# Layer 1's heads in four passes, a sum stage with four buffers, and an earlier first softmax

## The diff under test

Layer 1: both batches go through their heads in four passes, one for each block of 512 queries, and the projection of chunk C + 1 runs beside the pass of chunk C. Only the first chunk is projected alone. The output projection of a pass's four tiles runs two passes later, and units of both kinds share the two PSUM banks in one numbered list. Keys and values of the visits lie in one buffer each, cut into four sets for the short passes and two for the long ones. The bound on the scores is taken after each chunk, and the gate's Silu always runs on ScalarE out of PSUM.

Sum stage: four input buffers in place of two; the result is made in the input's buffer, which is loaded anew when its store is done. The two transposed feed-forward weights are loaded in four pieces each.

Front: batch 0's softmax (`sm_max_dve`, `sm_exp_act`, `sm_sum_dve`, `sm_mul_dve`) and the first 16 products of its merged weights run inside the front's last steps; the rest of batch 0's products come before batch 1's softmax is needed. The weights `w_q` and `w_k` are loaded from SyncE between the first side loads.

```diff
-PASSES = (((0, 1, 2, 3),), ((0, 1), (2,), (3,)))
+PASSES = (((0,), (1,), (2,), (3,)),) * 2
+VISITS = sorted(FIRST)
+T0 = [FIRST[P // NC, 16 * (P % NC)] for P in range(8)] + [2 * NT1]
+
+def fill_order():
+    fills = {t: [] for t in range(2 * NT1)}
+    for C in range(1, 9):
+        units = [("u", C, u) for u in range(26)] if C < 8 else []
+        halves = [("o", j, h) for P in ((C - 3,) if C < 8 else (5, 6)) if P >= 0
+                  for j in range(4 * P, 4 * P + 4) for h in range(2)]
+        items, t0, n = spread(units, halves), T0[C - 1], T0[C] - T0[C - 1]
+        for i, x in enumerate(items):
+            fills[t0 + n * i // len(items)].append(x)
+        if C < 8:
+            fills[t0 + n - 1] += [("u", C, u) for u in range(26, NU)]
+    return fills
+
+FIRST_UNITS = [(0, u) for u in range(NU)]
+NSETS = (4, 4, 2, 2)
+
+def visit_sets():
+    out, used = [], []
+    for bl, v in VISITS:
+        p, z = v // 16, v % 16 % NSETS[v // 16]
+        c0 = (512, 1024, 2048, 2048)[p] * z
+        c1 = c0 + 512 * (p + 1)
+        free = [n for n, (z1, a, b) in enumerate(used) if z1 == z or (a < c1 and c0 < b)]
+        after = FIRST[VISITS[free[-1] + 1]] if free else 0
+        out.append((z, c0, 1 + sum(z1 == z for z1, a, b in used), after))
+        used.append((z, c0, c1))
+    return {x: out[n] for n, x in enumerate(VISITS)}
...
     def p0_dve(e):
...
+            if k == NP:
+                sm_mul_dve(e, 0)
             q_hat_dve(e, j + 1)
+            if k == 10:
+                sm_max_dve(e, 0)
+            if k == 12:
+                sm_sum_dve(e, 0)
...
     def p0_pe(e):
...
+            if k == NP:
+                for n in range(16):
+                    m_pe(e, n)
...
     def a_load_sp(e, j):
-        if j >= 2:
-            e.wait_ge(a_t, j - 1)
-        e.dma_start(out=a_x[j % 2], in_=x_in[128 * j:128 * j + 128, :]).then_inc(a_xin[j % 2], 16)
+        if j >= 4:
+            e.wait_ge(a_st[j % 4], slot4(j - 4))
+        e.dma_start(out=a_x[j % 4], in_=x_in[128 * j:128 * j + 128, :]).then_inc(a_xin[j % 4], 16)
...
     def a_act(e):
...
-            if j >= 2:
-                e.wait_ge(a_st[j % 2], slot(j - 2))
-            e.activation(a_so[j % 2], a_x[j % 2], AF.Identity, bias=ln_nb2[:, j:j + 1],
+            e.wait_ge(a_xbd, j + 1)
+            e.activation(a_x[j % 4], a_x[j % 4], AF.Identity, bias=ln_nb2[:, j:j + 1],
                          scale=ln_r2[:, j:j + 1]).then_inc(a_t, 1)
...
+    def bank_free_pe(e, *item):
+        n = FILL_NO[item]
+        if n < 2:
+            return
+        kind, a, b = FILL_LIST[n - 2]
+        if kind == "u":
+            e.wait_ge(*evac(NU * a + b))
+        else:
+            e.wait_ge(o_ev, 2 * a + b + 1)
...
     def visit_sp(e, bl, v):
+        n, qs = v % NH, PASSES[bl][v // NH]
+        z, b0, count, after = SETS[bl, v]
+        if n == 0:
+            stored_sp(e, NC * bl + v // NH)
+        if after:
+            e.wait_ge(h_O, after)
...
     @block.tensor
...
-            if t < NT1:
-                for C, u in units_at(t // NST, t % NST):
-                    u_pe(e, C, u)
-            elif t < 2 * NT1:
-                for x in omm_at(t - NT1):
-                    o_mm(e, x // 16, x // 8 % 2, x % 8)
+            if t < 2 * NT1:
+                for x in FILLS[t]:
+                    fill_pe(e, *x)
```

More of the change, by code:

```diff
@@ L116, with spread, load_points @@
 FIRST = {(x[0], x[1]): t for t, x in enumerate(ATT) if x[9]}
-N_OMM = 28 * 16
-O_AT = 16
-NPRE = 6
+VISITS = sorted(FIRST)
 NU = 34
 NC = 4
+T0 = [FIRST[P // NC, 16 * (P % NC)] for P in range(8)] + [2 * NT1]
+def spread(units, halves):
+    out, n = list(units), len(units) + len(halves)
+    for i, x in enumerate(halves):
+        out.insert(n * i // max(len(halves), 1) + 1, x)
+    return out
+def fill_order():
[10 more added lines that the diff above has]
+    return fills
+FILLS = fill_order()
+FIRST_UNITS = [(0, u) for u in range(NU)]
+FILL_LIST = [("u", C, u) for C, u in FIRST_UNITS] + [x for t in range(2 * NT1) for x in FILLS[t]] + [
+    ("o", j, h) for j in range(28, 32) for h in range(2)]
+FILL_NO = {x: n for n, x in enumerate(FILL_LIST)}
+NSETS = (4, 4, 2, 2)
[5 more added lines that the diff above has]
+        c1 = c0 + 512 * (p + 1)
+        i = len(out)
+        free = [n for n, (z1, a, b) in enumerate(used) if z1 == z or (a < c1 and c0 < b)]
[3 more added lines that the diff above has]
+    return {x: out[n] for n, x in enumerate(VISITS)}
+SETS = visit_sets()
+def load_points():
+    at, points = -1, {}
+    for n, (bl, v) in enumerate(VISITS):
+        at = max(at, n - NSETS[v // 16] + 1, -1)
+        points.setdefault(max(at, -1), []).append((bl, v))
+    return points
+LOADS = load_points()
 def build():
@@ L231, in build @@
     a_xT = [m(D), m(D)]
-    a_x = [m(2 * D).bitcast(F32) for _ in range(2)]
-    a_so = [m(2 * D).bitcast(F32) for _ in range(2)]
+    a_x = [m(2 * D).bitcast(F32) for _ in range(4)]
     a_xb = [mem[:, 77824 + D * z:77824 + D * z + D] for z in range(2)]
@@ L314, in build @@
     m_ps, m_ev = sem("m_ps"), sem("m_ev")
-    a_xin, a_ps, a_t, a_s = sem2("a_xin"), sem("a_ps"), sem("a_t"), sem("a_s")
+    a_xin, a_ps, a_t, a_s = [sem(f"a_xin{i}") for i in range(4)], sem("a_ps"), sem("a_t"), sem("a_s")
     a_xbd, a_tr, a_xTd, d_tr, d_ev = [sem(n) for n in ("a_xbd", "a_tr", "a_xTd", "d_tr", "d_ev")]
-    a_st = sem2("a_st")
+    a_st = [sem(f"a_st{i}") for i in range(4)]
     w4_in, w4_st = [sem(f"w4_in{i}") for i in range(4)], sem2("w4_st")
@@ L331, in build @@
     aug_set = sem("aug_set")
-    h_in, h2_in, aug2_set = sem2("h_in"), [sem(f"h2_in{i}") for i in range(4)], sem("aug2_set")
+    h_in = [sem(f"h_in{i}") for i in range(4)]
     h_S, h_E, h_D, h_O = sem("h_S"), sem("h_E"), sem("h_D"), sem("h_O")
@@ L590, in mp_chunk, with mp_sp @@
         return mp_f[i][:, D * c:D * c + D]
[L592 to L597, removed]
+    def mp_sp(e, i):
+        for h in range(2):
+            e.dma_start(out=grp(mp_f[i], D)[:, 4 * h:4 * h + 4, :],
+                        in_=w_mp[i].rearrange("(c p) d -> p c d", p=128)[:, 4 * h:4 * h + 4, :]
+                        ).then_inc(mp_in[2 * i + h], 16)
     def mp_act(e):
@@ L827, in p0_sp @@
     def p0_sp(e):
-        for i in range(4):
-            side_sp(e, i)
+        side_sp(e, 0)
+        mp_sp(e, 0)
+        side_sp(e, 1)
+        mp_sp(e, 1)
+        side_sp(e, 2)
+        e.wait_ge(bc_out, 3)
+        cv_sp(e, -1)
+        side_sp(e, 3)
         e.wait_ge(mp_w, EC)
@@ L873, in p0_dve @@
                 x_quant_dve(e, k, 0, 4)
-            if k + 1 < NP:
+            if 0 <= k and k + 1 < NP:
                 ln_rs_dve(e, k + 1)
@@ L1030, in sm_dve @@
             rows = slice(64 * hh, 64 * hh + 64)
-            e.tensor_tensor(grp(attn[rows, :], 128)[:, :, 64 * hh:64 * hh + 64],
-                            grp(sm_sc[rows, :], HD), rep(sm_pn[rows, :], NH, HD),
+            e.tensor_tensor(grp(sm_part(attn, bl)[rows, :], 128)[:, :, 64 * hh:64 * hh + 64],
+                            grp(sm_part(sm_sc, bl)[rows, :], HD), rep(sm_part(sm_pn, bl)[rows, :], EC, HD),
                             ALU.mult).then_inc(at_set, 1)
[L1036 to L1068, removed]
+    def m_pe(e, n):
+        bl, i, half = n // 32, n % 16 // 2, n % 2
+        if n == 0:
+            e.wait_ge(cv_w, EC)
+            e.wait_ge(tr_ev, TRN["o", EC - 1] + 1)
+        if n % 32 == 0:
+            e.wait_ge(at_set, 2 * bl + 2)
+        if n < 4:
+            e.wait_ge(p0_ev, 4 * NT - 3 + n)
+        else:
+            e.wait_ge(m_ev, n - 3)
+        if n % 32 < 16:
+            e.matmul(pb[n % 4], attn[:, 1024 * bl + 128 * i:1024 * bl + 128 * i + 128],
+                     woT[:, D * i + 512 * half:D * i + 512 * half + 512],
+                     start=True, stop=True).then_inc(m_ps, 1)
+            return
+        if n % 32 == 16:
+            e.wait_ge(m_ev, n)
+        for c in range(EC):
+            mm = e.matmul(pb[n % 4], wv[:, D * c + 128 * i:D * c + 128 * i + 128],
+                          m_H[:, D * c + 512 * half:D * c + 512 * half + 512],
+                          start=(c == 0), stop=(c == EC - 1))
+        mm.then_inc(m_ps, 1)
@@ new lines, in m_act @@
+    def m_act(e, n):
+        bl, i, half = n // 32, n % 16 // 2, n % 2
+        cs = slice(512 * half, 512 * half + 512)
+        if n == 16:
+            for z in range(2):
+                e.wait_ge(xq_st[z], 256)
+        e.wait_ge(m_ps, n + 1)
+        if n % 32 < 16:
+            e.activation(m_H[:, D * i + 512 * half:D * i + 512 * half + 512], pb[n % 4],
+                         AF.Copy).then_inc(m_ev, 1)
+        else:
+            e.activation(m_T[bl][i][:, cs], pb[n % 4], AF.Copy, scale=RS2).then_inc(m_ev, 1)
@@ L1071, in a_load_sp, with sm_dve, m_all_pe, sm_m_act @@
+    def sm_dve(e):
+        sm_max_dve(e, 1)
+        sm_sum_dve(e, 1)
+        sm_mul_dve(e, 1)
+    def m_all_pe(e):
+        for n in range(16, 64):
+            m_pe(e, n)
+    def sm_m_act(e):
```

(145 more changed lines are left out.)

312 lines of the change are left out of this document (117 added, 195 removed).

## The program it belongs to

```
xn = layernorm(x)                                  # layer 0
q, k, v = xn @ normalized(w_q, w_k, w_v).T         # 16 heads of 64
attn = softmax(einsum('bnsh,bnsk->bnhk', norm(q), norm(k) / sqrt(S)))   # 64 x 64 per head
s = (xn * 0.5 + (attn applied to v) @ w_o.T * 0.5) / sqrt(0.5)
g = silu(fp4_linear(silu(fp4_linear(xn, w_gate)) * fp4_linear(xn, w_up), w_down))
x = x + s * g
xn = layernorm(x)                                  # layer 1
q, k, v = xn @ Wq.T + bq, xn @ Wk.T + bk, xn @ Wv.T + bv
o = softmax(causal(q @ k.T / sqrt(64))) @ v        # 2048 x 2048 per head
s = o @ Wo.T + bo
x = x + s * silu(xn @ sign(weight).T)
```

## Where the time went without the edit

| | before |
|---|---|
| time, median of 3 runs | 3469.3 us (3467.52 to 3471.72) |
| profiled execution, its time | 3487.05 us |
| span of its slowest core (core 1) | 3485.5 us |
| TensorE matmuls busy | 2770.8 us (79%) |
| VectorE busy | 2150.1 us (62%) |
| ScalarE busy | 1886.8 us (54%) |
| bytes moved by DMA | 410.17 MB, mean 118 GB/s |
| mean granted TensorE clock, core 1 | 0.912 |

### One profiled run, no edit

The page is one execution under the profiler, slowest core; times in us unless marked ns, Lnnn a source line. Parts: engine busy times, 40 slices in busy tenths (PEclk is TensorE's granted clock), DMA queues, the critical chain, the costliest instruction groups (busy, mean ns, idle before and its releaser), DMA issues.

```text
span 3485.5 us, 47386 instructions; the slowest of 8 cores (3441.0 to 3485.5 us)
## 1 busy us (share of the span) xinstructions
PE 2770.8 (79%) x14270; PEld 1323.7 (38%) x14270; DVE 2150.1 (62%) x3212; ACT 1886.8 (54%) x2549; POOL 297.2 (9%) x488
## 2 busy tenths in 40 slices
PE   2145566668556799999999998799899999878897
PEld 1122233333223344444444444344344444333332
DVE  6588899985345378777887778435334434354334
ACT  5466677674434324444444444310377777788874
POOL 0000011110000000000000000222111111100000
PEclk9977777878788999999999999899999999899877
DMA  6322244441554411222212222633333332588664
GB/s 198 123 97 97 97 167 168 149 165 65 191 197 168 159 35 57 73 70 73 69 57 73 70 73 66 224 103 113 88 90 73 92 84 60 131 244 203 152 152 138
DMA packets 255676, 410.17 MB, mean 118 GB/s; under 512 B 158012, under 2 KB 160060, under 8 KB 254022
## 3 DMA queue, kind: packets, MB, share of 16 engines
q1 hardware_dynamic: 210630, 253.49, 25.3%
q0 software_dynamic: 42688, 145.26, 11.7%
q10 hardware_dynamic: 2112, 8.39, 0.8%
HBM read 261.71 MB, written 145.23 MB: 117 GB/s over the span
## 4 chain that ended last, share of the span: by engine, by line
PE 52%; issue 18%; ACT 11%; DVE 10%; DMA 9%; DVEq 0%; SPq 0%; ACTq 0%; POOL 0%; POOLq 0%
PE ps_u L1283 7%; PE ps_o L1290 7%; PE ps_s L1305 7%; PE ps_s L1662 6%; PE ps_u L1490 6%; PE ps_o L1676 5%; PE ps_u L1502 5%; DMA mem<-x_in 4%; ACT mem L1687 3%; DVE mem L379 3%; PE ps_u L1771 2%; PE ps_s L477 2%; DVE mem L377 1%; DMA mem<-w_o 1%; DMA mem<-w_v 1%
## 5 line engine op out<-in xcount | busy, mean ns | idle before, releaser
L1687 ACT ACTIVATE mem<-ps_s 128x1024 bf16<-128x1024 f32 (+2 forms) x640 | 549.1, 894 | 203.2 <-PE ps_s L1662 193.8
L477 PE MATMUL ps_s<-identb_sb,mem 128*128 128x128 bf16 x2016 | 182.9, 248 | 313.7 <-ACT mem L507 179.8
L1662 PE MATMUL ps_s<-mem 65*128 65x512 bf16 (+3 forms) x1280 | 357.5, 362 | 78.5 <-ACT mem L1687 72.4
L1676 PE MATMUL ps_o<-mem 128*128 128x512 bf16 (+3 forms) x1280 | 358.0, 362 | 15.7 <-DVE mem L1694 14.7
L1283 PE MATMUL ps_u<-mem 128*128 128x512 bf16 (+1 forms) x1536 | 339.3, 364 | 2.8 <-DMA mem<-xqT 2.8
L1305 PE MATMUL ps_s<-mem 128*128 128x512 bf16 x1408 | 340.2, 385 | 0.0
L1290 PE MATMUL ps_o<-mem 128*128 128x512 bf16 (+1 forms) x1536 | 335.9, 362 | 0.0
L1378 ACT ACTIVATE mem<-ps_u 128x512 f32<-128x512 f32 x192 | 107.8, 562 | 381.9 <-PE ps_u L1283 240.1
L477 PEld LDWEIGHTS ps_s<-identb_sb,mem 128*128 128x128 bf16 x2016 | 152.1, 112 | 364.6 <-issue 343.9
L1490 PE MATMUL ps_u<-mem 128*128 128x512 bf16 x1024 | 237.9, 386 | 17.7 <-DVE mem L1514 17.7
L1416 DVE TENSOR_TENSOR mem<-mem,ps_o 128x512 f32<-128x512 f32 x192 | 123.2, 642 | 208.1 <-PE ps_o L1290 118.0
(11 more groups left out here) (183 smaller groups left out, 4112.4 us busy)
## 6 DMA issues: line engine op xcount, KB each, us to landing
mem<-x_in SPq DMA_DIRECT2D x64, 512.0 KB, 4.2
mem<-x_in SPq DMA_DIRECT2D x16, 1024.0 KB, 6.5
s_tm<-mem POOLq DMA_DIRECT2D x32, 512.0 KB, 4.0
mem<-s_tm SPq DMA_DIRECT2D x32, 512.0 KB, 5.9
x<-mem POOLq DMA_DIRECT2D x32, 512.0 KB, 7.4
g<-mem POOLq DMA_DIRECT2D x32, 512.0 KB, 2.9
mem<-x SPq DMA_DIRECT2D x32, 512.0 KB, 5.3
out<-mem POOLq DMA_DIRECT2D x32, 512.0 KB, 5.4
```

The source lines that it names most:

```text
L477: mm = e.transpose(ps[:, 128 * b:128 * b + 128], x[:, 128 * b:128 * b + 128], identb)
L1662: mm = e.matmul(ps_s[t % 2][:, off:off + w], kt[z][:, 128 * jb:128 * jb + 128], qt[z][:, q0:q0 + w], start=True, stop=True)
L1676: mm = e.matmul(ps_o[m4 % 2][:, q0 - 512 * q4:q0 - 512 * q4 + w], vt[z][:, 128 * jb:128 * jb + 128], PT[t % 3][:, off:off + w], start=(jb ...
L1687: e.activation(PT[t % 3][:, 0:tot], ps_s[t % 2][:, 0:tot], AF.Exp, scale=0.125).then_inc(h_E, 1)
```

## On the chip

New time over old: 0.9597, so faster.

The changed kernel takes 3334.8 us against 3471.72 us of the kernel before on the same chip: a ratio of 0.9597, 95% interval 0.9581 to 0.9614. On this chip some executions show a lower granted clock on one die and are some per cent longer; they are left out of every comparison here.

A forecast was written before the change was run, and what follows sets the result against it. TensorE was taken as the bound from layer 1's projections on. Gains of 25 us (front), 80 us (sum stage) and 80 us (layer 1) summed to 185 us, giving 3285 us, in a range of 3210 to 3375.

The forecast's parts named there:

- The front: Around the first softmax: batch 0's softmax and sixteen products move into earlier gaps, batch 1's softmax hides behind products; gain 25 us.
- the sum stage: Sum stage: four buffers allow four loads under way, so half of ScalarE's 159.2 us wait for input tiles goes; gain 80 us.
- layer 1: From the projections on: projection units and output projection spread over all heads, TensorE the bound, 1131 us against 1211; gain 80 us.
- 4912 at 479 per 100 us take 1025 us: Layer 1's heads after the change: 4912 matmuls run at the rate seen beside batch 0's heads, taking 1025 us.
- batch 0's heads: Layer 1 before the change: 2320 matmuls beside batch 0's heads were put at 484 us.
- The kernel before: Layer 1 before the change: 142 units alone, the matmuls beside batch 0 and batch 1, and the tail made 1211 us.
- the stretch of the 142 units: Start of layer 1 before the change: 142 units alone, 1136 matmuls, were put at 249 us.
- a slip in the sum: Layer 1 before the change: 1664 matmuls beside batch 1's heads at about 385 per 100 us were put at 432 us.
- The way to the other side: Layer 1's visits: 128 short ones instead of 64 each wait 1.6 us for loads, losing 205 us: 3490 us; slower: 0.06.

## Review

### Why the prediction was right and wrong

**The main cause.** The kernel became faster because of what stands ahead of the feed-forward stage: with the new order of the front's loads alone it took 3410.8 us (a single run) instead of 3470.9, with the new sum stage alone 3412.3 us, and with front and sum stage together, layer 1 left as it was, 3334.5 us, as fast as the whole change (3334.8 us). The four passes of layer 1, the largest part of the diff, gave 3 us by these runs, within their noise, and 8 us by the median core of the two traces.

**Direction and total: right, by errors that largely cancel.** 185 us of gain were forecast and 137 measured. The front was put about 50 us too low, the sum stage about 20 us and layer 1 over 70 us too high. That the total came out near is luck.

**The sum stage: the mechanism right, the size too large.** Half of ScalarE's 159.2 us of waiting for input tiles was to go, 80 us in all, since four loads can be under way though a buffer is free only when its result is stored. The wait fell by 60 us, the stage by 64 us in the trace, and the kernel by 59 us when this part ran alone. What was not foreseen is the share of the weight loads: with four buffers, but each of the two 5.6 MB weights loaded whole, the kernel took 3431 us, so that the loading in quarters is worth 16 to 19 of the 59 us. Beside a whole load the store that frees a buffer took 22 us to land, and the next tile was asked for only then. The Trainium skill, Perfetto Trace Analysis, section DMA Optimizations, says that splitting DMAs into smaller chunks may allow some to start sooner, and that where the DMA engines are generally idle the overall task may complete sooner. Here the stage became shorter with DMA busy for 0.59 of it, and the longest wait for a tile fell from 21.5 to 9.0 us.

**The front: a term left out.** The prediction counted only the softmax and the products that moved (25 us; 17 to 18 measured). It had no term for the reordered loads, and so put them at nothing. They gave 60 us. An exchange of two lines gave 52 us by itself (3421.3 us): the pieces of `w_v` and `w_o` are asked for ahead of the side load instead of behind it. The full diff makes this exchange, though the description of the change names only the loads of `w_q` and `w_k`; whether those bring the other 8 us is not shown. SyncE's program issues in order, the side load waits for VectorE to free a buffer, and behind it stood the pieces for which ScalarE waited 44.5 and 20.4 us. VectorE then waited 29.4 us for ScalarE's square roots. The rows to see this were in the trace of the kernel before; the prediction looked at the front only around the softmax.

**Layer 1: the step that failed** is "4912 at 479 per 100 us take 1025 us", the time of the matmuls beside the heads. The passes took 1133.4 us, that is 433 matmuls per 100 us. The rate came from one good window of batch 0's heads, where units and steps were mixed evenly, 130 units over 320 steps of all lengths; and over the whole of those heads the kernel before made only 2320 matmuls in 501 us, 463 per 100 us, at which 4912 take 1061 us, 36 us more than forecast. In the new order each pass but the last gets 34 to 42 items (a unit, or half a tile of the output projection, of eight matmuls each), though the passes have 32, 64, 96 and 128 steps, and the last gets 16 for its 128. The long passes, in which ScalarE has most to do, have least filler to hide behind, and the filler comes in lumps of eight matmuls, 1.73 us, in which ScalarE runs dry while the bare steps leave TensorE waiting for it. For the output projection the lumps are new: the kernel before issued it one or two matmuls to a step. Of the 108 us that the passes took beyond the forecast, the last pass has 42 (640 matmuls at 479 per 100 us are 134 us; it took 175.5) and batch 0's fourth pass 26 (848 are 177 us; it took 203.3). TensorE's idle time among the heads was 88.9 us before and 91.8 us after.

With the same items cut into single matmuls and spread evenly, the last pass took 150.3 us and the kernel 3301.6 us, some 30 us below the changed kernel. So the grain is shown to be one cause: all passes together took 1091.2 us, 42 of the 108 us less. For the other 66 us no run separates the causes. The last pass is then near ScalarE's own work, 136.4 us busy, so that the uneven share of items would be the next to try; that was not run.

**The kernel before** was put too low as well: 1211 us were worked out for its layer 1, and its own trace shows 1277. Of these 66 us, 35 lie in the stretch of the 142 units (284 us against 249), where TensorE once waited 13.1 us for VectorE to empty a PSUM bank, VectorE 14.7 us for a store of queries, and GpSimd issued that store only behind four fills of a buffer of 1.8 us each. The same wait stands in the changed kernel (18.7 us; there GpSimd first waits for a store and makes two fills of 3.5 us), whose first chunk took 90.6 us for 60 us of matmuls. Another 17 us are batch 0's heads (501 us against 484), for the choice of the window, and 17 us are a slip in the sum: beside batch 1's heads it has 1664 matmuls, but 28 tiles of 16 and the heads' own 1280 are 1728.

**The way to the other side**, that each of 128 visits waits 1.6 us for its loads (205 us in all, a price taken from no row), is there but small: TensorE's waits for such loads sum to 20.6 us over all visits, and they did not go with the finer filler (22.2 us), which was faster all the same.

The Trainium skill, Perfetto Trace Analysis, section Optimization Strategy, says that where the busiest engine changes over time, interleaving the regimes may improve performance in addition to optimizing within each. Here interleaving in lumps gave 3 to 8 us, and the same interleaving in single matmuls some 30 us more.

### What to carry to other kernels

Before spreading work of one engine into the gaps of another, compare the length of one piece with the slack of one step: here lumps of eight matmuls, 1.73 us, beside exponentials of 1.02 us cost some 30 us. An average rate from a well mixed window does not hold for a badly mixed one; giving each stretch as much filler as it has slack would follow from this, but was not tried. On a queue that is issued in order, look at what stands behind each waiting load: a two-line exchange was worth 52 us here. When parts of a change lie in separate stages, the stage's start and end in the two traces show which part pays.

### What was not expected of the hardware

A weight load of 5.6 MB held up 512 KB transfers that ran beside it, stores as well as loads. In the kernel before, the two input tiles asked for behind the two weight loads took 16.7 and 17.9 us to land, where the tiles of the stage took 4.1 us in the median. With four buffers and whole weights it was two stores, issued by another engine (GpSimd), that took 22.1 and 22.5 us (3.6 in the median), about as long as the weight loads (23.7 and 23.0 us); the tiles asked for after them landed in 3.7 and 5.5 us. With quarters of 1.4 MB, which landed in about 10 us, the longest store took 9.7 us and the longest tile 10.1 us in the run of the new sum stage alone, and 10.0 and 14.5 us in the changed kernel.
